# Dealing the slots of a sorted neighbour list over partitions in another order

## What was changed

The 64 sorted slots of a group are written to `slots_twice` in another order, before the transpose puts them on partitions. Slot s = 32h + 8r + e (h is 0 or 1, r from 0 to 3, e from 0 to 7) now goes to place 32h + 4e + r; before, it went to place s. So two neighbours in the sorted list lie four partitions apart, and slots 0 to 31 stay on the first 32 places. The single write of both copies becomes two, one for each copy, and the semaphore that the transpose waits for counts two for each unit. Nothing else is changed: the same columns are found, the same rows are gathered, and indices, weights and rows all follow the new order.

```diff
--- before.py
+++ after.py
@@ -19,6 +19,7 @@
 SUB = 512
 SEGS = 8
 SLOTS = P // 2
+SLOT_STEP = 8
 PAIRS = 8
 GROUP_COLS = 2
 OCTET = 8
@@ -600,7 +601,7 @@
                 last.then_inc(parts_merged, 1)
 
             def turn_slots(i):
-                pe.wait_ge(slots_ready, i + 1)
+                pe.wait_ge(slots_ready, GROUP_COLS * (i + 1))
                 rows = slice(0, units[i].groups)
                 nc.tensor.transpose(lists_ps[:, rows], slots_twice[rows, :, :].rearrange("p a c -> p (a c)"),
                                     ident[rows, rows]).then_inc(slots_turned, 1)
@@ -777,9 +778,11 @@
                         order.link(nc.vector.match_replace(left, top[:, 8 * r:8 * r + 8], taken, TAKEN))
                         taken = left
                 nc.vector.tensor_copy(full[rows, 1, i:i + 1], top[:, SLOTS - 1:SLOTS])
-                nc.vector.tensor_scalar(
-                    slots_twice[rows, :, :], top.rearrange("p (o c) -> p o c", o=1).broadcast_to([u.groups, 2, SLOTS]),
-                    MIDDLE * N, None, ALU.add).then_inc(slots_ready, 1)
+                for g in range(GROUP_COLS):
+                    nc.vector.tensor_scalar(
+                        slots_twice[rows, g, :].rearrange("p (h e r) -> p h r e", h=2, e=SLOT_STEP),
+                        top.rearrange("p (h r e) -> p h r e", h=2, e=SLOT_STEP),
+                        MIDDLE * N, None, ALU.add).then_inc(slots_ready, 1)
 
             def place_unit(i, order):
                 u = units[i]
```

## The computation

```python
h0 = jnp.maximum(_layernorm(x, axis=-1), 0.0)
h = h0 @ W1 + b1
e = leaky_relu((h @ a1)[:, None] + (h @ a2)[None, :] + b2, 0.2)
attention = softmax(where(adj > 0, e, -1e12), axis=1)
x = x + elu(attention @ h)
```

## Where the time went without the edit

| | |
|---|---|
| time, median of 3 runs | 975.36 us (973.88 to 976.58) |
| time of the profiled execution | 978.46 us |
| its span in the trace | 976.7 us |
| TensorE / VectorE / ScalarE / GpSimd busy | 71% / 53% / 61% / 56% |
| mean granted TensorE clock | 0.854 of full speed |
| DMA packets | 115336, 337.09 MB, mean 345 GB/s |

### One profiled run, no edit

The page is one execution under the profiler, slowest core; times in us unless marked ns, Lnnn a source line. Parts: engine busy times, 40 slices in busy tenths (PEclk is TensorE's granted clock), DMA queues, the critical chain, the costliest instruction groups (busy, mean ns, idle before and its releaser), DMA issues.

```text
span 976.7 us, 9893 instructions
## 1 busy us (share of the span) xinstructions
PE 689.6 (71%) x2613; PEld 408.7 (42%) x2654; DVE 514.7 (53%) x1926; ACT 600.4 (61%) x498; POOL 549.2 (56%) x557
## 2 busy tenths in 40 slices
PE   1788786675867687668767768676787777777554
PEld 0555563243533354335434534243353433345343
DVE  8667666332472337322751346463734557777752
ACT  0666565776767667666775666666566666567411
POOL 2111111477637772777167743777777575777762
PEclk9999998786977887778887877998987897898777
DMA  8999999999999999999999999999999999999321
GB/s 300 322 344 362 361 359 361 391 390 373 382 358 394 391 387 371 382 375 367 369 372 392 369 369 356 394 374 359 365 329 375 349 378 364 367 371 373 99 62 47
DMA packets 115336, 337.09 MB, mean 345 GB/s; under 512 B 20084, under 2 KB 37351, under 8 KB 115280
## 3 DMA queue, kind: packets, MB, share of 16 engines
q1 hardware_dynamic: 78928, 277.50, 76.4%
q0 software_dynamic: 27136, 50.57, 15.8%
q10 hardware_dynamic: 9216, 8.39, 2.5%
HBM read 344.85 MB, written 16.81 MB: 370 GB/s over the span
## 4 chain that ended last, share of the span: by engine, by line
DMA 36%; DVE 22%; PE 15%; issue 9%; ACT 9%; POOL 7%; SPq 0%; POOLq 0%; ACTq 0%; DVEq 0%
DMA adj_sb<-adj 35%; PE ps L624 8%; ACT signs L471 8%; POOL gathered L454 7%; DVE slots L775 6%; PE ps L584 4%; DVE winners L760 3%; DVE winners L777 3%; DVE merged L777 3%; PE ps L561 2%; DMA gathered<-table,index 1%; DVE stats L672 1%; DVE exp_out L842 1%; DVE gathered L700 1%; DVE weights L825 0%
## 5 line engine op out<-in xcount | busy, mean ns | idle before, releaser
L454 POOL DMA_INDIRECT gathered<-table,index x512 | 518.3, 1012 | 269.7 <-issue 150.7
L471 ACT ACTIVATE signs<-adj_sb,below 128x2048 bf16<-128x2048 int32 x256 | 508.9, 1999 | 193.4 <-DMA adj_sb<-adj 190.7
L584 PE MATMUL ps<-signs,scaled 128*128 128x512 bf16 (+2 forms) x996 | 289.9, 430 | 211.5 <-ACT signs L471 209.1
L624 PE MATMUL ps<-gathered,weights 128*128 128x258 f32 x1024 | 286.4, 443 | 20.6 <-DVE weights L825 14.6
L624 PEld LDWEIGHTS ps<-gathered,weights 128*128 128x128 f32 x1024 | 229.7, 228 | 87.2 <-DVE weights L825 33.8
L584 PEld LDWEIGHTS ps<-signs,scaled 128*128 128x128 bf16 (+2 forms) x1024 | 94.3, 107 | 371.2 <-ACT signs L471 272.0
L760 DVE MAX8 winners<-ps 128x8 f32<-128x128 f32 x512 | 107.6, 283 | 190.5 <-PE ps L584 190.4
L806 DVE TENSOR_TENSOR logits<-s_spread,gathered 128x64 f32<-128x64 f32 x64 | 14.3, 223 | 168.2 <-DMA gathered<-table,index 167.7
L442 POOL DMA_DIRECT2D table<-gathered x32 | 23.5, 735 | 117.7 <-DVE s_cols L704 117.7
L506 ACT ACTIVATE relu_out<-ps,recip 128x256 f32<-128x256 f32 x64 | 29.9, 468 | 59.3 <-DVE recip L835 59.2
L561 PE MATMUL ps<-w_ext,gathered 128*128 128x258 f32 x256 | 63.9, 393 | 0.4 <-DVE s_cols L704 0.2
(11 more groups left out here) (89 smaller groups left out, 380.8 us busy)
## 6 DMA issues: line engine op xcount, KB each, us to landing
adj_sb<-adj SPq DMA_DIRECT2D x256, 1024.0 KB, 15.2
table<-gathered POOLq DMA_DIRECT2D x32, 257.0 KB, 8.1
x_sb<-x SPq DMA_DIRECT2D x16, 512.0 KB, 12.6
gathered<-table,index POOLq DMA_INDIRECT x512, 5.7
out<-result ACTq DMA_DIRECT2D x64, 128.0 KB, 6.4
w_ext<-L_gnn_W SPq DMA_DIRECT2D x1, 256.0 KB, 3.7
bound<-L_gnn_a SPq DMA_DIRECT2D x2, 128.0 KB, 6.5
w_ext<-L_gnn_b SPq DMA_DIRECT2D x1, 128.0 KB, 4.0
```

The lines of the kernel that those rows point to most:

```text
L454: pool.indirect_dma_start(out=gathered[:, t % RING, q, 0:ROW], out_offset=None, in_=table, in_offset=bass.IndirectOffsetOnAxis(ap=index[:, ...
L471: nc.scalar.activation(signs[:, n % SIGN_RING, :, :], adj_sb[:, n % ADJ_RING, :, :], ACT.Sign, bias=below[:, :]).then_inc(signs_done, 1)
L584: last = nc.tensor.matmul(sums[k % 2][rows, cols], scaled[:, at, 0:u.groups], signs[:, n % SIGN_RING, t, cols], start=False, stop=(at == u ...
L624: last = nc.tensor.matmul(out_ps[q], weights[:, q, i, :], gathered[:, t % RING, i, :], start=(i == 0), stop=(i == PAIRS - 1))
```

## Measured

New time over old: 0.9712, so faster.

The changed kernel took 948.17 us (median, 946.08 to 949.26), the kernel before 975.97 us beside it: a ratio of 0.9712 with a 95% interval of 0.9683 to 0.9740, 27.8 us less. The profiled execution took 946.08 us, with a span of 944.3 us.

The account below looks back on a forecast made before the run. The prediction took the adjacency stream, paced by the fullest DMA engine, as the bound. Of 75 us at most it took 55 us, let 60% (33 us) return, with the tail unchanged, and forecast 942 us, range 908 to 968.

Parts of the forecast that it names:

- the adjacency stream: Over the busy middle of the kernel, adjacency blocks arriving by DMA set the pace; `adj_sb` is 35% of the last-ending chain.
- the tail would keep its length: The part of the kernel after 903 us was to stay as long as before.
- eight partitions to an engine: In the gathers, each DMA engine serves eight partitions, so a full engine fetches 8 rows per gather.
- fall from 8 rows to 5: In each gather, the fullest engine was to go from 8 rows to 5 by an even deal.
- 3 rows of 49 ns: Most the fullest engine could save over 512 gathers, at about 49 ns a row: 75 us.
- the blur of list lengths: Varying list lengths blur the edge of the empty slots, so the gathers' relief was taken as 55 us, not 75 us.
- 60% return: Of the 55 us relief on the fullest engine, 60% was to come back in the kernel's time: 33 us.
- little room above its mean: The stream moved 356 to 371 GB/s in slices with few gathers, little above its mean, so not all relief returns.
- the total rate takes over: Ring depth, ScalarE's 2 us per block and the engines' total rate were to limit the stream after the relief.
- The strongest way to the other side: In the gathers, formerly empty packets now carrying rows add 18 us; if balance buys nothing, 993 us; chance of slower 0.08.
- half of the queue's mean: Price of each newly filled gather packet: about half of the software queue's mean of 91 ns a packet.

Follow-up runs that it names:

- sixteen groups of four: The changed kernel with another slot order, slot 16r + e going to place 4e + r: 945.0 us beside 973.84 us for the kernel before, ratio 0.9711.
- tail over four engines: The changed kernel with slots 0 to 31 in place and slot 32 + 4r + e at place 32 + 8e + r: 950.87 us beside 968.98 us before, ratio 0.9805.

## Looking back

### Why the prediction was right

**The cause.** The gain comes from relief of the fullest of the sixteen DMA engines, and not from the number of rows, which stays the same. Empty slots stood at the end of each sorted list, so by a count from the inputs two of the eight engines that serve a list fetched 7.4 and 6.5 rows per gather and the emptiest 3.8; the change leaves 5.4 on the fullest. The kernel takes an adjacency block only when its transfer is complete to the last part, so the stream ran at the pace of the fullest. Three runs isolate this. With the new order on one half of the partitions alone, where the fullest engine of the other half keeps 7.4 rows, the time stayed within 0.4% of the old one (ratio 0.9983). With another order that gives every engine the load of the change but fills the packets in another way, the gain was that of the change (0.9711 beside 0.9712). With slots exchanged between the two packets of one engine, so that packets changed and loads did not, there was no gain (0.9999). What these runs show is that groups of partitions share a limit and that the fullest group counts; that the limit is the DMA engine itself, and not something else that goes with the same partitions, no run tests.

The completion increments in the traces show the unevenness too: sixteen arrive for each block, read here as one from each engine. The time from the first to the last of the sixteen, median over the blocks whose first increment came from 200 to 860 us of the span, on those semaphores on which every increment was recorded, beside the fullest load and the ratio of times:

```
                              spread               fullest load   ratio
before                        8.5 us (194 blocks)  7.41           1
changed (four apart)          4.7 us (120 blocks)  5.42           0.9712
sixteen groups of four        4.4 us  (41 blocks)  5.42           0.9711
tail over four engines        6.9 us  (40 blocks)  6.26           0.9805
one half only                 8.6 us (154 blocks)  7.41           0.9983
eight apart                   9.7 us (154 blocks)  7.98           1.0063
exchanged within an engine    8.4 us (155 blocks)  7.41           0.9999
```

The fuller the fullest engine, the longer the spread and the time, in all seven kernels.

**What bounds the kernel.** The prediction put the adjacency stream on the path and said that the tail would keep its length. Both held: in the profiled executions the last block's signs started 32 us earlier (915.4 to 883.1 us), the span ended 32 us earlier, and ScalarE's wait for blocks fell from 191 to 132 us.

**Which partitions an engine serves.** The prediction argued from eight partitions to an engine and the tail of a list on neighbours, which leaves open whether the eight lie in a row. Its fall from 8 rows to 5 holds only if they don't: counted for eight in a row, this change leaves 8.0 rows on the fullest engine, as before, and should have given nothing. The runs decide it: with neighbours eight partitions apart, the even deal if an engine served eight in a row, the kernel was 0.63% slower than before, and neighbours four apart gave the gain. Packets of no row number 5796 before and 2150 after, as many as groups of four neighbouring slots are empty. The Trainium skill, page "DMA: Bandwidth & Descriptors", section "The descriptor swizzle", gives an engine two runs of four partitions that lie 32 apart, and engines 0 to 7 to the first 64 partitions. It states this for a plain transfer to 128 partitions; these runs agree for the indirect gather: the fullest loads counted by that rule (7.98, 7.41, 6.26 and 5.42 rows) order the times of all seven kernels, and with one half of the partitions left alone nothing was gained (0.9983).

**The size of the relief.** The prediction took 3 rows of 49 ns as the most, 75 us, and 55 us after the blur of list lengths. Counted, the fullest engine went from 7.41 to 5.42 rows, and 1.99 x 512 x 49 ns is 50 us. The term was some 10% too large, as the lengths of the lists, 25 to 59 around a mean of 39.9, blur the edge more than was taken off for it.

**How much came back.** The prediction let 60% return, 33 us; 27.8 us of 50 us is 56%. The share came out close, but it was chosen and not worked out, so that is in part luck. The prediction's reason was that the stream had little room above its mean, as slices with few gathers moved 356 to 371 GB/s. That reading failed: from 340 us on, the changed kernel's slices with few gathers moved up to 401 and 406 GB/s. Part of the missing rest has a place: the 109 gathers from 180 to 340 us, a fifth of all, ran with the same rate before and after (383 and 380 GB/s, 50 and 49 blocks), and 30 of the 512 gathers start with the last block or after it. Without these 139 the relief would be 36 us. That the total rate takes over at a higher level fits a changed kernel that holds 390 to 395 GB/s with a DMA share of 1.03 from 340 to 820 us, where the old one averaged 360 to 377, but no run tested what holds it there. Why the first 160 us of the gathers gained nothing stays open: the spread of a block's increments fell there too, from 5.5 to 2.8 us (49 and 28 blocks), so a shorter spread alone doesn't make the stream faster. With neighbours eight apart that stretch did lose (374 GB/s).

**The dose.** Fullest loads of 7.98, 7.41, 6.26 and 5.42 rows gave ratios of 1.0063, 1, 0.9805 and 0.9712. From the second to the last, 0.0288 over 1.99 rows is 1.4% or 14 us for each row per gather, 28 ns for a single row of the fullest engine. The step from 7.41 to 6.26 rows gives 1.7% for a row and that from 6.26 to 5.42 gives 1.1%; within the intervals this is a proportion, and no threshold. The pace of the blocks says the same without the time before 340 us: from there to the last block, ScalarE began one every 3.47, 3.35 and 3.29 us with 7.41, 6.26 and 5.42 rows.

**The strongest way to the other side.** The prediction feared that filling packets which had been empty would cost 18 us. It cost nothing that could be measured: with empty packets cut from 5796 to 83 and engine loads kept, the ratio was 0.9999 (0.9981 to 1.0017). A packet's time went with its rows (11 ns without a row, 51 with one, 94 with two), so moving rows between packets of one engine moves no time. Pricing a packet at half of the queue's mean was the error, as that mean was nearly all rows. The count was off as well: the change fills 7 more packets per gather (3646 of 512 gathers), not 12.

### What to carry to other kernels

When a transfer skips some of its elements, ask which DMA engines the skipped ones belong to: a sorted list with its empty slots at the end unloads some engines and leaves the fullest as it was, and everything that shares the engines waits for the fullest. An even mean DMA share hides this, so look for waits on transfers beside a rate below the best slices, and at the spread of the completion increments of one transfer. Deal the elements by the mapping of the transfer at hand, and test the mapping with a deal that is even only under the rival one: here eight apart lost 0.6% where four apart gained 2.9%.

### What the runs showed of the hardware

- A gather moved its rows in packets of four neighbouring partitions. In the trace of the kernel before, a packet of no row took 11 ns in the mean, of one row 51, of two 94, of three 141 and of four 190 (median 162, stores of the table among them). So a row cost 40 to 50 ns wherever it stood in its packet, and a skipped one hardly anything.
- The mean DMA share hardly showed the unevenness: it was 1.01 to 1.02 from 180 to 820 us in the kernel before, and 1.01 to 1.03 in the changed one. At 1.01 to 1.02 the old kernel moved 360 to 383 GB/s, the changed one up to 395 at 1.03. A share of 1 doesn't say that the engines move all they can.
- Relief on one half of the partitions was worth nothing measurable (0.9983, interval 0.9960 to 1.0007), and 0.6 rows more on the fullest engine, with neighbours eight apart, cost 0.6%.
